# An FFT mixer on eight cores: one half of each softshrink goes from VectorE to ScalarE and GpSimd

## The chip, the cores and the metric

The kernel runs on the 8 cores of one Trainium2 chip. Every core works on its own images and nothing is exchanged between cores. The metric is the device time in microseconds (us) of the slowest core, as the median of runs. The engines are called PE (TensorE, the matmuls), DVE (VectorE), ACT (ScalarE), POOL (GpSimd) and SP (SyncE, which here only issues DMAs).

## The reference, cut to what matters

The input is `x` of shape (16, 32, 32, 384). The block that the change touches is the frequency mixer of the first layer, on the normalised `x`:

```python
h = jnp.einsum('bhwc,cm->bhwm', x, w_pw1)             # 384 -> 768 channels
bias = star_scale * jnp.maximum(h, 0.0) ** 2 + star_bias
f = jnp.fft.rfft2(bias, axes=(1, 2), norm='ortho')    # 32 x 17 frequencies, complex
xr, xi = f.real, f.imag                               # as 8 blocks of 96 channels
o1r = relu(xr @ w1[0] - xi @ w1[1] + b1[0]); o1i = relu(xi @ w1[0] + xr @ w1[1] + b1[1])
o2r = o1r @ w2[0] - o1i @ w2[1] + b2[0];     o2i = o1i @ w2[0] + o1r @ w2[1] + b2[1]
fc = softshrink(o2r, 0.01) + 1j * softshrink(o2i, 0.01)   # sign(v) * max(|v| - 0.01, 0)
y = jnp.fft.irfft2(fc, s=(32, 32), axes=(1, 2), norm='ortho') + bias
x = x + y @ w_pw2                                     # 768 -> 384 channels
```

A second layer follows (a gate over four stencils, then a 1x1 convolution), which needs the means of other images. So each core runs the mixer over NI = 6 images: four for the gate and two of its own.

## The kernel before, in words

The five engines have programs written by hand, each a fixed order of instructions that runs strictly in turn; semaphores are the only link between them. An engine whose next instruction waits holds back everything behind it. Nothing is reordered by a scheduler.

For each image `b` the program has these stages: the inverse transform of the image before (`inverse_cols`, `back`, `inverse_rows`), the first pointwise matmul (`pw1`), the forward transform (`transform` on PE, `fold_copy` on ACT, `fold` and `fold_even` on DVE, `fold_odd` on POOL), the two complex layers, and the second pointwise matmul (`pw2`, lines 667 to 669), which runs while the spectrum is still there.

The two complex layers run in UNITS = 8 units per image. A unit `v` is a pair of channel blocks and one half of the frequencies: even units have 288 columns, odd ones 256. PE does layer 1 of unit `u` and then layer 2 of unit `u - 1` in one step `u`, for `u` from 0 to 8; in step 8 there is only layer 2 of unit 7. ACT makes `mid` (line 918) and its rounded copy `mid_hi` (line 920); POOL makes the remainder `mid_lo` (line 1497); PE multiplies both (lines 632 to 634 and 645).

Layer 2 of a unit leaves four items in PSUM, `n = 4v` to `4v + 3`: first the real parts of two blocks, then the two imaginary ones. The residual is added in the frequency domain, so each item becomes softshrink(z) plus the spectrum. DVE does it in two instructions, in `shrunk`: the upper half with the spectrum (line 1081, max and add) and the lower half (line 1085, min and add). The second counts `soft_sb`. This happens in step `v + 2` of DVE's order.

Items lie in PSUM banks in turn. From item 16 on there are five: `l2_at(n) = (n - 16 + 4) % 5`. PE may write item `n` only after the item that had the bank before is finished (`freed_by(n)`, waited for on `soft_sb` in `layer2_x`). For the last unit this gives: item 28 after item 23, 29 after 24, 30 after 25, and 31 after 26. Items 24 to 27 are those of unit 6, and 26 is imaginary.

The finished spectrum `mix_soft` is split again into `mix_hi` (ACT, line 931, `mixed_hi`) and `mix_lo` (POOL, line 1504, `mixed_lo`), in groups of three tiles. Both engines do the groups of units 2 and 3 in steps 6 and 7 and those of units 7 and 6 after the last step. The first `pw2` matmuls need the groups of units 2 and 3.

Blocks 3 and 7 go to a buffer `last_soft` and are copied by DMA (`move_last`, line 516) into the free partitions of the other tiles. On SP these DMAs stand behind the ones of `move_spectrum` (line 508). In step 5 DVE does `real_columns` (lines 1092 to 1098), which waits for these pieces, and then `within` for the normalisation of the image before (lines 1141 to 1147); PE waits for that in step 5 with a small matmul (line 555, `group_mean`) between layer 2's matmuls.

Of the kernel before, what the change touches and what calls it, by code (L numbers as in the profile page):

```python
# [13 lines left out]
P = 128  # L14
# [16 lines left out]
LAM = 0.01  # L31
# [144 lines left out]
def build(nc, x, w_pw1, star, mlp1_in, mlp2_in, w_pw2, c1w, c1b, clw, clb, c2, gate_w, gate_b, tables, stencils, out, at):  # L176
    with ExitStack() as ctx:
# [3 lines left out]
        def sem(name):  # L181
            return ctx.enter_context(nc.semaphore(name))
# [140 lines left out]
        l1_ps, mid_sb, mid_hi_sb, mid_lo_sb = sem("l1_ps"), sem("mid_sb"), sem("mid_hi_sb"), sem("mid_lo_sb")  # L323
        w2_hi_sb, w2_sb = sem("w2_hi_sb"), sem("w2_sb")
        l2_ps, upper_sb, soft_sb = sem("l2_ps"), sem("upper_sb"), sem("soft_sb")
        mix_hi_sb, mix_sb = sem("mix_hi_sb"), sem("mix_sb")
        spec_moved = [[sem(f"spec_moved_{m}_{j}") for j in range(HT)] for m in range(2)]
        pieces_moved = [sem(f"pieces_moved_{half}") for half in range(2)]
# [79 lines left out]
        def soft_of(n):  # L408

            kb, half, part = item(n)  # L410
            if kb % HB == HT:
                lo, hi = SPLIT[half]
                return last_soft[half].rearrange("p (f r n) -> p f r n", r=2, n=H)[:, :, part]
            return half_of(mix_soft[tile_of(kb)], half)[0:BS, :, part]

        def last_of(m, half):

# [468 lines left out]
        def _(act):  # L886
# [25 lines left out]
            def hidden(b, u, i):  # L912
# [6 lines left out]
                act.wait_ge(mid_sb, 3 * UNITS * b + c + 1)  # L919
                fn(mid_hi[u // 4][:, u % 2, i, 0:hi - lo], mid[:, u % 2, i, 0:hi - lo], ACT.Copy).then_inc(mid_hi_sb, 1)  # L920

            def mixed_hi(b, v):

                m, half = v // 4, v % 2
                if half:
                    act.wait_ge(soft_sb, 4 * UNITS * b + soft_done(v))
                    act.wait_ge(pieces_moved[half], MOVED * (2 * b + m + 1))
                else:
                    act.wait_ge(real_sb, HT * (2 * b + m + 1))
                for tile, half in splits_of(v):  # L930
                    fn(kept_of(mix_hi[:, tile], half), kept_of(mix_soft[tile], half), ACT.Copy).then_inc(mix_hi_sb, 1)  # L931

            def w_pw2_upper(k):
                act.wait_ge(w_pw2_loaded, 16)
                fn(w_pw2_hi[:, k, :], w_pw2_in[:, k, :], ACT.Copy).then_inc(w_pw2_hi_sb, 1)
# [38 lines left out]
            def iteration(b):  # L974
                tail, more, own = b > 0, b < NI - 1, b - 1 - NGATE
                for n in range(2 * KC) if tail else ():
                    inverse_cols(b - 1, n)
                for n in range(NT):
                    relu(b, n)
                for t in range(1, NT, 2) if tail else ():  # L980
                    back(b - 1, t)
                for n in range(NT, 2 * NT):
                    relu(b, n)
                    for group in groups_beside(n) if tail else ():
                        fold_copy(b, *group)
                if not tail:
                    for n in range(NT, 2 * NT):
                        for group in groups_beside(n):
                            fold_copy(b, *group)
                    signed_weights()  # L990
                for u in range(UNITS + 1):
                    for group in group_of(u, 0):
                        fold_copy(b, *group)
                    if u < UNITS:
                        hidden(b, u, 0)
                        hidden(b, u, 1)
                        hidden(b, u, 2)
                    for group in group_of(u, 1):
                        fold_copy(b, *group)
                    if u in (6, 7):  # L1000
                        mixed_hi(b, u - 4)
                    if not tail and 1 <= u <= 2 * HT:
                        w_pw2_upper(u - 1)
                if own >= 0:
                    shifted(own, 0)
                    shifted(own, 1)
                if b == NGATE:
                    gate_exp()
                act.wait_ge(l2_ps, 4 * UNITS * (b + 1))
# [27 lines left out]
        def _(dve):  # L1037
# [32 lines left out]

            def shrunk(b, n):

                kb, half, part = item(n)
                lo, hi = SPLIT[half]
                z, into = l2_bank[l2_at(n)][0:BS, 0:hi - lo].rearrange("p (f n) -> p f n", n=H), soft_of(n)
                if n < 4:
                    ge(dve, pw2_ps, NP2 * b)
                if kb == HB + HT:
                    dve.wait_ge(pieces_moved[half], MOVED * (2 * b + 1))
                dve.wait_ge(l2_ps, 4 * UNITS * b + n + 1)  # L1080
                v.scalar_tensor_tensor(into, z, above_at[:, kb, part:part + 1],  # L1081
                                       spec[:, slot(kb), part, lo:hi].rearrange("p (f n) -> p f n", n=H),
                                       ALU.max, ALU.add).then_inc(upper_sb, 1)
                dve.wait_ge(upper_sb, 4 * UNITS * b + n + 1)
                v.scalar_tensor_tensor(into, z, below_at[:, kb, part:part + 1], into, ALU.min, ALU.add).then_inc(soft_sb, 1)  # L1085

            def real_columns(b, m):
# [185 lines left out]
            def layer2_biases():  # L1273

                dve.wait_ge(const_in, 16 * NCONST)
                v.tensor_scalar(below_at[:, :, :], bias2[:, :, :], -1.0, -LAM, ALU.mult, ALU.add)
                for m in range(2):
                    v.tensor_copy(bias2_tiles[0:BS, HT * m:HT * (m + 1), :], bias2[:, HB * m:HB * m + HT, :]).then_inc(bias2_read, 1)
                dve.wait_ge(bias2_read, 2)
                v.tensor_scalar(above_at[:, :, :], bias2[:, :, :], -1.0, LAM, ALU.mult, ALU.add).then_inc(bias2_step, 1)  # L1280
                for n, (lower, upper, raw) in enumerate(((w2x_lo, w2x_hi, w2x_raw), (w2y_lo, w2y_hi, w2y_raw))):
                    dve.wait_ge(w2_hi_sb, n + 1)
                    v.tensor_tensor(lower[:, :, :], raw, upper[:, :, :], ALU.subtract).then_inc(w2_sb, 1)

            def layer2_bias_rows():

                dve.wait_ge(bias2_step, 1)
                dve.wait_ge(spec_ps, 4 * HT)
                for kind in (1, 2):
                    v.tensor_scalar(bias_rows[:, :, kind], bias2_tiles[:, :, :].unsqueeze(3).to_broadcast([P, 2 * HT, 2, H]),  # L1290
                                    2.0, None, ALU.mult)
# [182 lines left out]
        def _(pool):  # L1474
# [16 lines left out]
            def hidden_lo(b, u):  # L1491

                lo, hi = SPLIT[u % 2]
                for i in range(3):
                    pool.wait_ge(mid_hi_sb, 3 * UNITS * b + 3 * u + i + 1)
                    at_ = (slice(0, P), u % 2, i, slice(0, hi - lo))
                    g.tensor_tensor(mid_lo[at_], mid[at_], mid_hi[u // 4][at_], ALU.subtract).then_inc(mid_lo_sb, 1)  # L1497

            def mixed_lo(b, v):

                before = HT * {2: 0, 3: 1, UNITS - 1: 2, UNITS - 2: 3}[v]
                for n, (tile, half) in enumerate(splits_of(v)):
# [12 lines left out]
            def iteration(b):  # L1515
# [90 lines left out]
```

## Time and profile before

| | us |
|---|---|
| median of 3 runs (882.0 to 882.72) | 882.28 |
| the profiled execution, its own time | 878.82 |
| span of its slowest core, core 2 | 876.6 |
| spans of all cores | 865.1 to 876.6 |

The profiled execution is 3.5 us shorter than the median of the runs; its span leaves 2.2 us around it. Times in the rows are us from the start of the span on core 2. The six images start their layer steps at about 66, 205, 335, 463, 595 and 724 us; they are called images 0 to 5 here. Image 0 has no image before it; images 4 and 5 carry parts of the second layer as well.

### The profile page before, as it was taken

Reading aid. Unit: us, or ns where it says so; the run is one execution under the profiler, and the core shown is the slowest. Engines: PE = TensorE matmul, PEld = TensorE weight load, DVE = VectorE, ACT = ScalarE, POOL = GpSimd, SP = SyncE. Lnnn points to the kernel's source line nnn. Section 1 sums busy time; section 2 is a strip of 40 time slices with the busy share of each in tenths; the row PEclk is TensorE's granted clock in tenths of the full one; section 3 lists DMA queues with packets and bytes.
Section 4 is the critical chain, followed back from the end, with each engine's and each line's share of the span. In section 5 each row is a group of like instructions: output and inputs, shape, how many; then the busy total and the mean of one; then the engine's idle time right before and its main releaser. Section 6 shows DMA issues by size and latency. Waiting matters only on the chain.

```text
span 876.6 us, 13763 instructions; the slowest of 8 cores (865.1 to 876.6 us)
## 1 busy us (share of the span) xinstructions
PE 807.9 (92%) x5114; PEld 693.1 (79%) x5114; DVE 566.0 (65%) x1442; ACT 316.4 (36%) x639; POOL 374.9 (43%) x551
## 2 busy tenths in 40 slices
PE   0969999999999999989999899999899999788986
PEld 0966769998769998769997669997679997566953
DVE  5474856477857477876377857377877377664364
ACT  2235541434441335432334432334442425332112
POOL 0354665246554246553345453345453346452200
PEclk9996999999979999999999979999999999969978
DMA  9510100200300100300200300200301100300003
GB/s 235 100 63 11 33 7 20 73 7 14 102 10 21 73 7 14 105 18 10 73 10 17 105 7 13 73 14 14 105 14 30 50 14 14 104 1 19 8 1 144
DMA packets 20006, 38.46 MB, mean 44 GB/s; under 512 B 8516, under 2 KB 9604, under 8 KB 19812
## 3 DMA queue, kind: packets, MB, share of 16 engines
q1 hardware_dynamic: 19940, 37.58, 15.4%
q8 instruction: 42, 0.69, 0.3%
q14 instruction: 24, 0.20, 0.1%
HBM read 24.39 MB, written 3.15 MB: 31 GB/s over the span
## 4 chain that ended last, share of the span: by engine, by line
PE 74%; DVE 16%; DMA 4%; issue 1%; ACT 1%; POOL 1%; SPq 1%; DVEq 0%; ACTq 0%
PE bank L602 8%; PE bank L580 6%; PE bank L667 6%; PE bank L569 6%; PE bank L570 6%; PE bank L571 6%; PE bank L668 6%; PE bank L669 6%; PE bank L612 4%; PE bank L712 4%; PE bank L645 3%; PE bank L736 3%; DMA mix_soft<-spec 3%; DVE mix_soft L1085 2%; DVE mix_soft L1081 2%; PE bank L723 2%
## 5 line engine op out<-in xcount | busy, mean ns | idle before, releaser
L1482 POOL TENSOR_TENSOR hid<-hid 128x384 f32<-128x384 f32 x96 | 85.5, 891 | 202.2 <-ACT hid L892 202.2
L1497 POOL TENSOR_TENSOR mid_lo<-mid,mid_hi 128x288 fp32r<-128x288 f32 (+1 forms) x144 | 109.3, 776 | 76.9 <-ACT mid_hi L920 75.4
L1504 POOL TENSOR_TENSOR mix_lo<-mix_soft,mix_hi 128x512 fp32r<-128x512 f32 x72 | 91.1, 1299 | 55.7 <-ACT mix_hi L931 55.7
L602 PE MATMUL bank<-spec,w 96*128 96x288 f32 (+1 forms) x384 | 108.3, 429 | 2.7 <-ACT spec L969 2.7
L569 PE MATMUL bank<-w_pw_hi,xn_hi 128*128 128x384 f32 x288 | 102.2, 355 | 8.2 <-DVE xn_lo L1169 8.2
L667 PE MATMUL bank<-w_pw_hi,mix_hi 128*128 128x384 f32 x288 | 99.7, 346 | 1.6 <-ACT xn_place L952 0.8
L570 PE MATMUL bank<-w_pw_lo,xn_hi 128*128 128x384 f32 x288 | 98.1, 341 | 0.0
L571 PE MATMUL bank<-w_pw_hi,xn_lo 128*128 128x384 f32 x288 | 98.0, 340 | 0.0
L668 PE MATMUL bank<-w_pw_lo,mix_hi 128*128 128x384 f32 x288 | 97.7, 339 | 0.0
L669 PE MATMUL bank<-w_pw_hi,mix_lo 128*128 128x384 f32 x288 | 97.6, 339 | 0.0
L892 ACT ACTIVATE hid<-bank 128x384 f32<-128x384 f32 x96 | 47.1, 491 | 134.5 <-PE bank L571 134.5
L1081 DVE SCALAR_TENSOR_TENSOR mix_soft<-bank,bias,spec 96x288 f32<-96x288 f32 (+1 forms) x144 | 70.2, 488 | 35.8 <-PE bank L645 35.7
L602 PEld LDWEIGHTS bank<-spec,w 96*128 96x128 f32 x384 | 75.0, 205 | 23.2 <-issue 9.3
L580 PE MATMUL bank<-tab,hid 128*128 128x136 f32 x576 | 83.6, 289 | 4.2 <-DVE mix L1058 4.2
L580 PEld LDWEIGHTS bank<-tab,hid 128*128 128x128 f32 x576 | 73.9, 192 | 16.3 <-issue 13.7
L1046 DVE TENSOR_TENSOR hid<-hid 128x384 f32<-128x384 f32 x48 | 27.8, 580 | 89.2 <-POOL hid L1482 89.2
L918 ACT ACTIVATE mid<-bank,bias1x 128x288 f32<-128x288 f32 (+1 forms) x96 | 46.7, 487 | 97.2 <-PE bank L602 96.7
L632 PE MATMUL bank<-mid_hi,w2x_hi 128*96 128x288 f32 (+1 forms) x192 | 63.3, 330 | 13.3 <-DVE spec L1085 8.5
L1085 DVE SCALAR_TENSOR_TENSOR mix_soft<-bank,below_at,mix_soft 96x288 f32<-96x288 f32 (+1 forms) x144 | 71.6, 497 | 5.1
L459 POOL TENSOR_TENSOR spec<-mix 128x136 f32<-128x136 f32 x72 | 34.2, 496 | 77.6 <-DVE mix L1058 77.6
L1056 DVE TENSOR_TENSOR mix<-bank,mix 128x272 f32<-128x272 f32 x72 | 31.4, 437 | 53.9 <-ACT mix L905 53.4
L920 ACT ACTIVATE mid_hi<-mid 128x288 fp32r<-128x288 f32 (+1 forms) x144 | 62.0, 430 | 4.6
(182 smaller groups left out, 1668.1 us busy)
## 6 DMA issues: line engine op xcount, KB each, us to landing
xin<-in_x SPq DMA_DIRECT2D x33, 512.0 KB, 5.5
spec<-spec SPq DMA_DIRECT2D x36, 136.0 KB, 2.3
mix_soft<-spec SPq DMA_DIRECT2D x36, 72.0 KB, 2.2
mix_soft<-spec SPq DMA_DIRECT2D x36, 64.0 KB, 2.0
x_last<-in_x SPq DMA_DIRECT2D x3, 512.0 KB, 5.5
out<-xin SPq DMA_DIRECT2D x6, 256.0 KB, 2.4
out<-x_last SPq DMA_DIRECT2D x6, 256.0 KB, 2.4
hid<-in_w_pw SPq DMA_DIRECT2D x3, 384.0 KB, 12.4
```

Source lines behind the costliest of these rows:

```text
L569: mm(o, hi, w_pw1_hi[:, k, cols], start=(k == 0), stop=False)
L570: mm(o, hi, w_pw1_lo[:, k, cols], start=False, stop=False)
L571: i = mm(o, xn_lo[:, k, t], w_pw1_hi[:, k, cols], start=False, stop=(k == KC - 1))
L580: i = mm(fold_banks(b, tile, parity)[t // 2][:, t % 2 * 2 * NFOLD:(t % 2 + 1) * 2 * NFOLD], hid_m[m][:, 2 * t + 1 - parity, j * P:(j + 1) ...
L602: t = mm(o, w1_of[r][:, kb, 0:P], spec[:, slot(kb), r, lo:hi], start=(r == 0), stop=(r == 1))
L667: mm(o, hi, w_pw2_hi[:, k, :], start=(k == 0), stop=False)
L668: mm(o, hi, w_pw2_lo[:, k, :], start=False, stop=False)
L669: t = mm(o, lo, w_pw2_hi[:, k, :], start=False, stop=(k == 2 * HT - 1))
L1081: v.scalar_tensor_tensor(into, z, above_at[:, kb, part:part + 1], spec[:, slot(kb), part, lo:hi].rearrange("p (f n) -> p f n", n=H), ALU.m ...
L1085: v.scalar_tensor_tensor(into, z, below_at[:, kb, part:part + 1], into, ALU.min, ALU.add).then_inc(soft_sb, 1)
L1497: g.tensor_tensor(mid_lo[at_], mid[at_], mid_hi[u // 4][at_], ALU.subtract).then_inc(mid_lo_sb, 1)
L1504: g.tensor_tensor(kept_of(mix_lo[tile], half), kept_of(mix_soft[tile], half), kept_of(mix_hi[:, tile], half), ALU.subtract).then_inc(mix_s ...
```

## The change

For the two imaginary items of a unit (`part` = 1) the first of DVE's two instructions is gone. In its place ACT writes `relu(z - (0.01 - b))` from PSUM into the target (new `upper_part`), and POOL adds the spectrum to it in place (new `joined`). DVE then only does the lower half, after waiting for POOL's `joined_sb`. Since relu(z - a) is max(z, a) - a, a constant is missing from the imaginary part, and two constants that are added later (`bias_rows`) are changed to make up for it. Real items stay as they were.

```diff
@@ act
+            def upper_part(b, n):
+                kb, part, z, into, _ = shrink_of(n)
...
+                act.wait_ge(l2_ps, 4 * UNITS * b + n + 1)
+                fn(into, z, ACT.Relu, bias=above_at[:, kb, part:part + 1]).then_inc(relu2_sb, 1)
@@ act, iteration
                 for u in range(UNITS + 1):
+                    for n in (4 * (u - 2) + 2, 4 * (u - 2) + 3) if u >= 2 else ():
+                        upper_part(b, n)
                     for group in group_of(u, 0):
                         fold_copy(b, *group)
...
+                for n in (4 * UNITS - 2, 4 * UNITS - 1):
+                    upper_part(b, n)
                 if own >= 0:
@@ dve
             def shrunk(b, n):
-                v.scalar_tensor_tensor(into, z, above_at[:, kb, part:part + 1],
-                                       spec[:, slot(kb), part, lo:hi].rearrange("p (f n) -> p f n", n=H),
-                                       ALU.max, ALU.add).then_inc(upper_sb, 1)
-                dve.wait_ge(upper_sb, 4 * UNITS * b + n + 1)
+                kb, part, z, into, behind = shrink_of(n)
+                if part:
+                    dve.wait_ge(joined_sb, imaginary(b, n))
+                else:
...
+                    v.scalar_tensor_tensor(into, z, above_at[:, kb, part:part + 1], behind, ALU.max, ALU.add).then_inc(upper_sb, 1)
+                    dve.wait_ge(upper_sb, imaginary(b, n))
                 v.scalar_tensor_tensor(into, z, below_at[:, kb, part:part + 1], into, ALU.min, ALU.add).then_inc(soft_sb, 1)
@@ pool
+            def joined(b, n):
+                into, behind = shrink_of(n)[3:5]
+                pool.wait_ge(relu2_sb, imaginary(b, n))
+                g.tensor_tensor(into, into, behind, ALU.add).then_inc(joined_sb, 1)
@@ pool, iteration
                 for u in range(1, UNITS):
+                    for n in (4 * (u - 2) + 2, 4 * (u - 2) + 3) if u >= 2 else ():
+                        joined(b, n)
                     if 2 <= u <= HT + 1:
                         fold_odd(b, HT + u - 2)
...
                     if u in (2 + 4, 3 + 4) and u < UNITS:
                         mixed_lo(b, u - 4)
+                for u in (UNITS, UNITS + 1):
+                    for n in (4 * (u - 2) + 2, 4 * (u - 2) + 3):
+                        joined(b, n)
                 mixed_lo(b, UNITS - 1)
                 mixed_lo(b, UNITS - 2)
```

What the order of the instructions is now is shown at two places. On POOL, from the `mixed_lo` group of unit 2 in step 6 to that of unit 3 in step 7 of image 1 and the first group after it, before the change (`mix_lo_53` to `_55` are the tiles of the first channel half, `_56` to `_58` of the second; `gst` is the small power for the normalisation):

```order
L1504 TENSOR_TENSOR mix_lo_55<-mix_soft_61,mix_hi 128x512
L1513 TENSOR_TENSOR gst<-gst,small 128x1
L1497 TENSOR_TENSOR mid_lo<-mid,mid_hi_52 128x256 x3
L1504 TENSOR_TENSOR mix_lo_53<-mix_soft_59,mix_hi 128x512
L1504 TENSOR_TENSOR mix_lo_54<-mix_soft_60,mix_hi 128x512
L1504 TENSOR_TENSOR mix_lo_55<-mix_soft_61,mix_hi 128x512
L1504 TENSOR_TENSOR mix_lo_56<-mix_soft_62,mix_hi 128x512
```

and after it (line 1528 is `joined`; 1535 is `mixed_lo`, 1522 `hidden_lo`, 1544 the power):

```order
L1535 TENSOR_TENSOR mix_lo_55<-mix_soft_61,mix_hi 128x512
L1528 TENSOR_TENSOR mix_soft_62<-mix_soft_62,spec 96x8x32
L1528 TENSOR_TENSOR mix_soft_63<-mix_soft_63,spec 96x8x32
L1544 TENSOR_TENSOR gst<-gst,small 128x1
L1522 TENSOR_TENSOR mid_lo<-mid,mid_hi_52 128x256 x3
L1535 TENSOR_TENSOR mix_lo_53<-mix_soft_59,mix_hi 128x512
L1535 TENSOR_TENSOR mix_lo_54<-mix_soft_60,mix_hi 128x512
L1535 TENSOR_TENSOR mix_lo_55<-mix_soft_61,mix_hi 128x512
L1528 TENSOR_TENSOR spec<-spec 96x9x32
L1528 TENSOR_TENSOR mix_soft_64<-mix_soft_64,spec 96x9x32
L1528 TENSOR_TENSOR spec<-spec 96x8x32
L1528 TENSOR_TENSOR mix_soft_64<-mix_soft_64,spec 96x8x32
```

The two additions of unit 5 (items 22 and 23) now stand behind the group of unit 2, and those of unit 6 (items 26 and 27, the ones with 96x9x32) behind the group of unit 3. On DVE, the four items of unit 6 in step 8 of the same image, before (`spec` is the target of blocks 3 and 7, which lies in the spectrum's memory):

```order
L1081 SCALAR_TENSOR_TENSOR spec<-bank,bias,spec 96x9x32
L1085 SCALAR_TENSOR_TENSOR spec<-bank,below_at,spec 96x9x32
L1081 SCALAR_TENSOR_TENSOR mix_soft_64<-bank,bias,spec 96x9x32
L1085 SCALAR_TENSOR_TENSOR mix_soft_64<-bank,below_at,mix_soft_64 96x9x32
L1081 SCALAR_TENSOR_TENSOR spec<-bank,bias,spec 96x9x32
L1085 SCALAR_TENSOR_TENSOR spec<-bank,below_at,spec 96x9x32
L1081 SCALAR_TENSOR_TENSOR mix_soft_64<-bank,bias,spec 96x9x32
L1085 SCALAR_TENSOR_TENSOR mix_soft_64<-bank,below_at,mix_soft_64 96x9x32
```

and after (line 1107 is the upper half, 1109 the lower):

```order
L1107 SCALAR_TENSOR_TENSOR spec<-bank,bias,spec 96x9x32
L1109 SCALAR_TENSOR_TENSOR spec<-bank,below_at,spec 96x9x32
L1107 SCALAR_TENSOR_TENSOR mix_soft_64<-bank,bias,spec 96x9x32
L1109 SCALAR_TENSOR_TENSOR mix_soft_64<-bank,below_at,mix_soft_64 96x9x32
L1109 SCALAR_TENSOR_TENSOR spec<-bank,below_at,spec 96x9x32
L1109 SCALAR_TENSOR_TENSOR mix_soft_64<-bank,below_at,mix_soft_64 96x9x32
```

The third and fourth items keep one instruction each, and that one waits for POOL.

## Rows read from the trace of the kernel before

**Rows 1.** The page, part 1: busy us (share of the span) and instructions by engine.
```profile
PE 807.9 (92%) x5114; PEld 693.1 (79%) x5114; DVE 566.0 (65%) x1442; ACT 316.4 (36%) x639; POOL 374.9 (43%) x551
```

**Rows 2.** Waits of PE from 200 to 800: us in total, times, longest us.
```profile
PE bank L555 <- DVE gst L1147: 15.7, 5, 7.2
PE bank L632 <- DVE spec L1085: 7.7, 15, 2.0
```

**Rows 3.** Groups by form: busy us, mean ns of one, idle time before and its releaser.
```profile
L1497 POOL TENSOR_TENSOR mid_lo<-mid,mid_hi 128x288 fp32r<-128x288 f32 x72 | 57.5, 817 | 55.4 <-ACT mid_hi L920 55.4
...
L1497 POOL TENSOR_TENSOR mid_lo<-mid,mid_hi 128x256 fp32r<-128x256 f32 x72 | 52.0, 736 | 21.6 <-ACT mid_hi L920 20.1
...
L1085 DVE SCALAR_TENSOR_TENSOR mix_soft<-bank,below_at,mix_soft 96x288 f32<-96x288 f32 x72 | 37.0, 514 | 2.6
L1081 DVE SCALAR_TENSOR_TENSOR mix_soft<-bank,bias,spec 96x288 f32<-96x288 f32 x72 | 36.3, 504 | 7.7 <-PE bank L645 7.7
...
L918 ACT ACTIVATE mid<-bank,bias1x 128x288 f32<-128x288 f32 x48 | 24.0, 500 | 55.6 <-PE bank L602 55.5
```

**Rows 4.** Timeline of POOL, image 4, steps 6 and 7: start, us, instruction.
```profile
641.05 3.74 POOL L1504 TENSOR_TENSOR mix_lo<-mix_soft,mix_hi 128x512 fp32r<-128x512 f32 x3
...
645.26 2.13 POOL L1497 TENSOR_TENSOR mid_lo<-mid,mid_hi 128x256 fp32r<-128x256 f32 x3
647.35 3.75 POOL L1504 TENSOR_TENSOR mix_lo<-mix_soft,mix_hi 128x512 fp32r<-128x512 f32 x3
```

**Rows 5.** Timeline of PE, image 4, step 8: the first matmul of item 31.
```profile
650.52 0.33 PE L632 MATMUL bank<-mid_hi,w2x_hi 128*96 128x256 f32 x1 [0.41 <-DVE spec L1085]
```

**Rows 6.** The same two engines in image 2: POOL's group of unit 3, PE's item 31.
```profile
388.19 3.74 POOL L1504 TENSOR_TENSOR mix_lo<-mix_soft,mix_hi 128x512 fp32r<-128x512 f32 x3
...
391.01 0.33 PE L632 MATMUL bank<-mid_hi,w2x_hi 128*96 128x256 f32 x1 [0.41 <-DVE spec L1085]
```

**Rows 7.** The same in image 3: POOL's groups of units 2 and 3, PE's item 31.
```profile
512.97 3.73 POOL L1504 TENSOR_TENSOR mix_lo<-mix_soft,mix_hi 128x512 fp32r<-128x512 f32 x3
...
519.87 3.75 POOL L1504 TENSOR_TENSOR mix_lo<-mix_soft,mix_hi 128x512 fp32r<-128x512 f32 x3
...
523.72 0.33 PE L632 MATMUL bank<-mid_hi,w2x_hi 128*96 128x256 f32 x1 [0.41 <-DVE spec L1085]
```

**Rows 8.** The same in image 0, from step 7, with the first matmul of pw2.
```profile
126.64 1.60 POOL L1497 TENSOR_TENSOR mid_lo<-mid,mid_hi 128x256 fp32r<-128x256 f32 x2 [0.92 <-ACT mid_hi L920]
...
131.16 3.75 POOL L1504 TENSOR_TENSOR mix_lo<-mix_soft,mix_hi 128x512 fp32r<-128x512 f32 x3
...
133.07 0.33 PE L632 MATMUL bank<-mid_hi,w2x_hi 128*96 128x256 f32 x1 [0.41 <-DVE spec L1085]
...
135.05 0.41 PE L667 MATMUL bank<-w_pw_hi,mix_hi 128*128 128x384 f32 x1 [0.53 <-POOL mix_lo L1504]
```

**Rows 9.** The same in image 5: POOL's group of unit 3, PE's item 31.
```profile
786.27 4.63 POOL L1504 TENSOR_TENSOR mix_lo<-mix_soft,mix_hi 128x512 fp32r<-128x512 f32 x3
...
791.60 0.50 PE L632 MATMUL bank<-mid_hi,w2x_hi 128*96 128x256 f32 x1 [0.41 <-DVE spec L1085]
```

**Rows 10.** Timelines of PE, SP and DVE in image 3, steps 4 and 5.
```profile
494.96 0.33 PE L632 MATMUL bank<-mid_hi,w2x_hi 128*96 128x256 f32 x1 [0.41 <-DVE mix_soft L1085]
...
494.66 6.16 SPq L516 DMA_DIRECT2D mix_soft<-spec  x6
...
500.81 0.52 DVE L1092 TENSOR_TENSOR spec<-mix_soft 128x64 f32<-128x64 f32 x1 [0.88 <-DMA mix_soft<-spec]
...
503.41 0.38 PE L555 MATMUL bank<-gst,tab 128*128 128x3 f32 x2 [2.19 <-DVE gst L1147]
```

**Rows 11.** Windows: us, busy PE, PEld, DVE, ACT, POOL; granted clock; DMA share; GB/s.
```profile
387.00:400.00 13.00, 11.79 (x73) 10.45 (x72) 11.42 (x33) 2.56 (x6) 5.81 (x6) 0.87 0.15 34
504.00:515.00 11.00, 11.00 (x52) 7.43 (x48) 4.08 (x10) 4.39 (x9) 4.37 (x5) 0.53 0.01 1
635.00:646.00 11.00, 11.00 (x79) 8.14 (x80) 8.16 (x18) 7.44 (x17) 7.32 (x9) 1.00 0.01 1
```

More of the change, by code:

```diff
@@ L325, in build @@
         l2_ps, upper_sb, soft_sb = sem("l2_ps"), sem("upper_sb"), sem("soft_sb")
+        relu2_sb, joined_sb = sem("relu2_sb"), sem("joined_sb")
         mix_hi_sb, mix_sb = sem("mix_hi_sb"), sem("mix_sb")
@@ L414, in soft_of, with shrink_of, imaginary @@
             return half_of(mix_soft[tile_of(kb)], half)[0:BS, :, part]
+        def shrink_of(n):
+            kb, half, part = item(n)
+            lo, hi = SPLIT[half]
+            z = l2_bank[l2_at(n)][0:BS, 0:hi - lo].rearrange("p (f n) -> p f n", n=H)
+            return kb, part, z, soft_of(n), spec[:, slot(kb), part, lo:hi].rearrange("p (f n) -> p f n", n=H)
+        def imaginary(b, n):
+            return 2 * (UNITS * b + n // 4) + n % 2 + 1
         def last_of(m, half):
@@ L920, in hidden @@
                 fn(mid_hi[u // 4][:, u % 2, i, 0:hi - lo], mid[:, u % 2, i, 0:hi - lo], ACT.Copy).then_inc(mid_hi_sb, 1)
+            def upper_part(b, n):
+                kb, part, z, into, _ = shrink_of(n)
+                if n < 4:
+                    ge(act, pw2_ps, NP2 * b)
+                if kb == HB + HT:
+                    act.wait_ge(pieces_moved[n // 4 % 2], MOVED * (2 * b + 1))
+                act.wait_ge(l2_ps, 4 * UNITS * b + n + 1)
+                fn(into, z, ACT.Relu, bias=above_at[:, kb, part:part + 1]).then_inc(relu2_sb, 1)
             def mixed_hi(b, v):
@@ L1071, in shrunk @@
             def shrunk(b, n):
[L1073 to L1080, printed above, removed]
-                v.scalar_tensor_tensor(into, z, above_at[:, kb, part:part + 1],
-                                       spec[:, slot(kb), part, lo:hi].rearrange("p (f n) -> p f n", n=H),
-                                       ALU.max, ALU.add).then_inc(upper_sb, 1)
-                dve.wait_ge(upper_sb, 4 * UNITS * b + n + 1)
+                kb, part, z, into, behind = shrink_of(n)
+                if part:
+                    dve.wait_ge(joined_sb, imaginary(b, n))
+                else:
+                    if n < 4:
+                        ge(dve, pw2_ps, NP2 * b)
+                    if kb == HB + HT:
+                        dve.wait_ge(pieces_moved[n // 4 % 2], MOVED * (2 * b + 1))
+                    dve.wait_ge(l2_ps, 4 * UNITS * b + n + 1)
+                    v.scalar_tensor_tensor(into, z, above_at[:, kb, part:part + 1], behind, ALU.max, ALU.add).then_inc(upper_sb, 1)
+                    dve.wait_ge(upper_sb, imaginary(b, n))
                 v.scalar_tensor_tensor(into, z, below_at[:, kb, part:part + 1], into, ALU.min, ALU.add).then_inc(soft_sb, 1)
@@ L1279, in layer2_biases @@
                 dve.wait_ge(bias2_read, 2)
-                v.tensor_scalar(above_at[:, :, :], bias2[:, :, :], -1.0, LAM, ALU.mult, ALU.add).then_inc(bias2_step, 1)
+                v.tensor_scalar(above_at[:, :, 0], bias2[:, :, 0], -1.0, LAM, ALU.mult, ALU.add)
+                v.tensor_scalar(above_at[:, :, 1], bias2[:, :, 1], -LAM, None, ALU.add).then_inc(bias2_step, 1)
                 for n, (lower, upper, raw) in enumerate(((w2x_lo, w2x_hi, w2x_raw), (w2y_lo, w2y_hi, w2y_raw))):
@@ L1289, in layer2_bias_rows @@
                 for kind in (1, 2):
-                    v.tensor_scalar(bias_rows[:, :, kind], bias2_tiles[:, :, :].unsqueeze(3).to_broadcast([P, 2 * HT, 2, H]),
-                                    2.0, None, ALU.mult)
+                    v.tensor_scalar(bias_rows[:, :, kind, 0], bias2_tiles[:, :, 0:1].to_broadcast([P, 2 * HT, H]), 2.0, None, ALU.mult)
+                    v.tensor_scalar(bias_rows[:, :, kind, 1], bias2_tiles[:, :, 1:2].to_broadcast([P, 2 * HT, H]), LAM, None, ALU.add)
                 i = v.tensor_scalar(bias_rows[:, :, 0], bias2_tiles[:, :, 0:1].unsqueeze(3).to_broadcast([P, 2 * HT, 2, H]),
```

## The prediction

> **What bounds the kernel now.** The first view is the table of busy time by engine [rows 1]: PE is busy for 92% of the span, DVE for 65%, POOL for 43%, ACT for 36%. So PE sets the time, and a change elsewhere counts only through what PE waits for. The second view is therefore PE's own waits [rows 2]. Over five images they are two: 15.7 us for `within` on DVE (the matmul of line 555), and waits of line 632, the first matmul of an item of layer 2, for a softshrink (7.7 us in the larger of its groups). The third view is the timeline around those waits.
>
> In step 8 PE has no layer 1 to do, so items 29, 30 and 31 each wait for the softshrink of items 24, 25 and 26; the rows of item 31 show the 0.41 us left of each such wait [rows 5 to 9]. Behind item 31 come the last matmuls of layer 2 and then pw2, so a delay of item 31 delays the rest of the image. Until now item 26 was DVE's own work. What the reader is to look for on POOL is that in steps 6 and 7 of images 2 and 4 the rows follow one another without a gap: the `mix_lo` group of unit 2 ends at 644.8, the `mid_lo` of unit 7 starts at 645.26, and the group of unit 3 ends at 651.10, which is later than PE's start of item 31 at 650.52 [rows 4, 5]. POOL is idle for more than half of the span, but not there.
>
> **The change, part by part.** It removes 96 of the 192 instructions of line 1081 (6 images, 16 imaginary items each). At 0.504 us for 288 columns [rows 3] that is at most 48 us of DVE. It adds 96 relus on ACT. The nearest row is line 918, also a relu from PSUM to SBUF with as many columns, 0.50 us [rows 3]. And it adds 96 additions on POOL. The trace shows none with this operand in place; the nearest rows are `mid_lo`, the same number of columns, two operands in SBUF: 0.82 us for 288 and 0.74 for 256 as single means [rows 3], 2.13/3 = 0.71 back to back [rows 4]. I take 0.71 for 256 and 0.77 for 288 columns.
>
> *Steps 2 to 5.* Here the new instructions are covered. A pair of imaginary items is ready when PE ends a unit of layer 2; ACT then waits for the first pair of layer 1's matmuls anyway, and two relus take 2 x 0.5 us of that wait. POOL's two additions fit before `fold_odd`. DVE comes to the imaginary items later than POOL finishes them, because two real items and the folds stand before them. So nothing becomes late, and DVE is earlier: in step 4 item 15 waited for item 11 until 494.96 [rows 10], and with items 10 and 11 one instruction shorter each (2 x 0.5) it can start 1.1 us sooner. That gain does not last. In step 5 PE waits for `within` until 503.41; this follows `real_columns`, which waits for the pieces' DMA until 500.81, and that DMA was issued at 494.66 [rows 10]. In SP's order it stands behind a DMA of `move_spectrum` that waits for POOL's `fold_odd`, which the change leaves where it was. So PE only waits 1.1 us longer there: 3.3 us in place of 2.2. I count 0; the bounds are 0 and -1.1 us in each of images 1 to 5.
>
> *Steps 6 to 8.* Now POOL's order decides. The additions of items 22 and 23 stand behind the group of unit 2, and those of items 26 and 27 behind the group of unit 3. Where POOL has no gap, the first two push that group back by 2 x 0.71 = 1.42 us. Item 26 is then added in 0.77, DVE's lower half takes 0.51 [rows 3], and two semaphore hops of about 0.05 make 0.6 of it. So item 31 starts at the end of the group + 1.42 + 0.77 + 0.6.
>
> - Image 4: 651.10 + 2.79 = 653.9, against 650.52 [rows 4, 5]: 3.4 us late.
> - Image 2: 388.19 + 3.74 + 2.79 = 394.7, against 391.01 [rows 6]: 3.7 us.
> - Image 3: here step 6 ran at the lower clock, and POOL had gaps. From the end of the group of unit 2 at 516.70: 1.42 + 0.5 (the power; in image 4 it lies between 644.79 and 645.26) + 2.13 + 3.75 + 0.77 + 0.6 = 525.9, against 523.72 [rows 7]: 2.2 us. Image 1 has the same pattern: 2.3 us.
> - Image 0: the group of unit 3 ends at 134.91, and the gap of 0.92 before the `mid_lo` of unit 7, with a smaller one behind it, takes up most of the push (I leave 0.1): item 31 at 134.91 + 0.1 + 0.77 + 0.6 = 136.4, against 133.07. But pw2 already waited for POOL, the last 0.53 us before 135.05 [rows 8]. Without that wait it would have followed item 31 by 135.05 - 0.53 - 133.07 = 1.45 us, so now it moves by 136.4 + 1.4 - 135.05 = 2.7 us.
> - Image 5: 786.27 + 4.63, a push of 1.1 and 1.4 give 793.4, against 791.60 [rows 9]: 1.8 us.
>
> The sum is 16.1 us. Behind item 31 nothing gives it back: DVE finishes item 30 about 0.5 us earlier against PE than before, but the second halves of pw2 were not waiting for it.
>
> The price of one addition is the weakest number. Its bounds are 0.5 us (DVE's instruction of the same shape) and 0.82 (the single `mid_lo`), three in a row, so 1.5 to 2.5 us in place of 2.2: 12 to 18 us in all. The Trainium skill (GPSIMD Engine Reference, section 3.1, Elementwise) puts a float32 `tensor_tensor` on GpSimd at 1.96 times its time on VectorE; on DVE's 0.50 that is an estimate of 1.0 us an addition, by which the sum would be about 5 us larger. The rows here give 0.82/0.50 = 1.6, and I go by the rows.
>
> *The clock.* PE's granted clock was 0.53 in step 6 of image 3, after its wait at 503.41, and 1.00 in image 4 [rows 11], with the same wait; so these waits sometimes bring the clock to its lower level, 1.2 GHz. The first costs 11 x 0.47 = 5.2 us. Where pw2 began after step 8 in image 2 it was 0.87 over 13 us, 1.7 us [rows 11]. The change makes both waits longer, by 1.1 us and by 2 to 4 us. A low step 6 also lets POOL catch up (2.2 in place of 3.5 us), so a further one is worth 5.2 - 1.3 = 3.9 us. Core 2 had two of the four (images 1 and 3) and a low start of pw2 in images 2 and 4. I count one more of the first kind and two of the second: 3.9 + 3.4 = 7.3 us. Bounds: none, and all (two and three more), 12.9 us.
>
> Against the profiled execution: 878.8 + 16.1 + 7.3 = 902.2. The median of the runs is 3.5 us above it, so 906 us.
>
> **The rivals.**
>
> *Every image falls to the lower clock in both places.* For it: the waits grow by half and more. Against it: the same wait fell low only in some of the images. 882.3 + 16.1 + 12.9 = 911 us. The Trainium skill (TensorE: Matmul & The Clock Gate, section What's actually happening) says that the throttled state is the default and that activity releases it; by that rule longer idle time can only add low stretches, and it speaks against this change. The trace agrees as far as it shows low stretches behind waits only.
>
> *The clock stays as it is.* POOL's queue alone: 882.3 + 16.1 = 898 us.
>
> *The relief of DVE decides, and the kernel is faster.* The place is step 4, price -1.1 us in five images: 882.3 - 5.5 = 877 us. It needs two things. The wait of step 5 must shrink too, though its DMA was issued by another wait. And the addition of item 26 must be done before PE asks: POOL would have to come to it 1.4 us (0.77 + 0.6) before 650.5, at 649.1, while it is in the group of unit 3 until 652.5. If both POOL groups were not in front, that would hold; they are.
>
> *The change moves work but not time.* DVE loses 48 us of busy time and PE never needed them, or the additions are as short as DVE's and part of step 4's gain stays: 16.1 falls towards 12 - 5.5 = 6.5 us, so about 889 us. This needs both bounds at once.
>
> **How the numbers follow.** The forecast, 906 us with its own range of 899 to 910, has 0.50. All low: 0.20. Clock unchanged: 0.17. Little moved: 0.03. Faster: 0.06. No change: 0.04. The range reaches from 890 (below the unchanged clock with the shorter additions, 894) to 918 (all low, with additions of 1.0 us, is 916), and leaves out the last cases. A measurement of this kernel can tell 0.2%, 1.8 us, from no change. Faster 0.06, same 0.04, slower 0.90.
>
> **What would show it.** In the changed profile DVE's busy time falls by 45 to 48 us, ACT's rises by as much and POOL's by 68 to 78, with 0.7 to 0.85 us an addition. In images 2 and 4 POOL has no gap from the first addition of step 7 to the one of item 27, the row of item 31 on PE is preceded by a wait of 2 us or more for DVE's lower half, itself behind POOL, and PE's wait at line 555 in step 5 grows to about 3.3 us. I am wrong if item 31 does not wait longer than before (then the reading of POOL's order fails), if the wait of step 5 does not grow (then the DMA was not what set it), or if the time grows with item 31 on time (then it is the clock or ACT alone, for instance a `mid` that waits behind the relus).

## The result, and the profile after

The changed kernel is slower: 902.9 us in the median of the undisturbed runs (901.2 to 905.6), 1.023 times the kernel before, interval 1.020 to 1.027, or about 20 us. Three of its six runs fell into a slower state in which one half of the chip shows a lower clock; all ratios here leave such runs out. Where two kernels are compared in parts, the numbers are means over the eight cores of their profiled runs: spans 872.1 before and 894.0 after, PE's waits in all 62.5 and 79.7 us, granted clock 0.957 and 0.943. So of 21.9 us of span 17.2 are waits of PE. The other 4.7 are PE's busy time, which grew by 4.8 us for the same instructions at the lower clock.

Part 1 of the page after (core 1), busy us, share and instructions; [rows 1] has it of before:

```profile
PE 815.8 (91%) x5114; PEld 700.4 (78%) x5114; DVE 544.7 (60%) x1349; ACT 357.8 (40%) x735; POOL 444.9 (49%) x647
```

ACT has 41 us more than in [rows 1], POOL 70 us more, but DVE only 21 us less (20 against the same core before), though 46.8 us of its work were taken away. Something else on DVE has become longer. PE's waits, core 2 as in [rows 2], the same images (200 to 815 us): in total, times, longest:

```profile
PE bank L643 <- DVE spec L1109: 17.7, 9, 5.2
PE bank L566 <- DVE gst L1171: 14.3, 5, 7.1
...
PE bank L761 <- DVE pool_in L1204: 1.6, 1, 1.6
```

The larger group of the waits for softshrinks (line 643, formerly 632) went from 7.7 to 17.7 us. The wait of step 5 (line 566, formerly 555) fell on this core from 15.7 to 14.3; in the mean of the eight cores it grew, from 14.8 to 16.3 over the five images. A third wait is new, for `pool_in`.

Two pictures stand behind the first of them. The timeline of image 2 on core 2, POOL, DVE and PE, answers to [rows 6]; a bracket is the idle time before the row and what ended it:

```profile
392.58 3.72 POOL L1535 TENSOR_TENSOR mix_lo<-mix_soft,mix_hi 128x512 fp32r<-128x512 f32 x3
...
396.26 0.78 POOL L1528 TENSOR_TENSOR spec<-spec 96x288 f32<-96x288 f32 x1
...
397.08 0.51 DVE L1109 SCALAR_TENSOR_TENSOR spec<-bank,below_at,spec 96x288 f32<-96x288 f32 x1 [2.49 <-POOL spec L1528]
397.74 0.50 PE L643 MATMUL bank<-mid_hi,w2x_hi 128*96 128x256 f32 x1 [2.08 <-DVE spec L1109]
```

This is the forecast: item 26 is added (line 1528) behind unit 3's `mix_lo` group, DVE waits 2.49 us for it, and item 31 starts after 2.08 us of waiting. The same place on core 1, the slowest:

```profile
398.85 2.15 POOL L1522 TENSOR_TENSOR mid_lo<-mid,mid_hi 128x256 fp32r<-128x256 f32 x3
398.94 7.24 DVE L1204 TENSOR_SCALAR pool_in<-mv,gst 128x3 f32<-128x3 f32 x1
400.92 3.74 POOL L1535 TENSOR_TENSOR mix_lo<-mix_soft,mix_hi 128x512 fp32r<-128x512 f32 x3
404.58 0.82 POOL L1528 TENSOR_TENSOR spec<-spec 96x288 f32<-96x288 f32 x1
405.32 0.82 POOL L1528 TENSOR_TENSOR mix_soft<-mix_soft,spec 96x288 f32<-96x288 f32 x1
406.09 0.50 DVE L1107 SCALAR_TENSOR_TENSOR spec<-bank,bias,spec 96x288 f32<-96x288 f32 x1
...
407.28 0.50 PE L643 MATMUL bank<-mid_hi,w2x_hi 128*96 128x256 f32 x1 [6.54 <-DVE spec L1109]
```

Here POOL goes through eight instructions without a gap, and an instruction of DVE on 128 x 3 numbers takes 7.24 us: it ends when POOL's last one ends. The real item 24 stands behind it on DVE, and PE waits 6.54 us before item 29. By then item 26 has been added (the row at 404.58), and item 31 waits for nothing. So there are two possible causes, POOL's order and a held-up DVE, in one and the same stretch; how much each costs the profile alone does not tell.

How regular the second is, the view of that one line shows (ns, least, median and most of four), before and after, both on core 1:

```profile
L1180 DVE TENSOR_SCALAR pool_in<-mv,gst x4: 403/696/699, 256.8 to 641.6; 128x3 f32<-128x3 f32 x4
```
```profile
L1204 DVE TENSOR_SCALAR pool_in<-mv,gst x4: 2066/4510/7236, 265.8 to 664.8; 128x3 f32<-128x3 f32 x4
```

Over the eight cores it took 0.28 to 0.80 us before and 0.69 to 7.24 after, and it ended within 0.1 us of the end of a POOL instruction each time. In images 1 to 3 of the changed kernel PE waited 1 us or more before item 29 in just those 22 of 24 cases in which it took 2 us or more.

### The profile page after: what moved, and what is told of

It is laid out like the page before. It is cut to its first block, busy times and chain, and to the rows that moved or that the text cites. A ratio compares the mean times of both kernels' runs of the same rounds, so it can differ in the third digit from the quotient of the medians.

```text
span 901.1 us, 13862 instructions; the slowest of 8 cores (886.8 to 901.1 us)
## 1 busy us (share of the span) xinstructions
PE 815.8 (91%) x5114; PEld 700.4 (78%) x5114; DVE 544.7 (60%) x1349; ACT 357.8 (40%) x735; POOL 444.9 (49%) x647
## 4 chain that ended last, share of the span: by engine, by line
PE 74%; DVE 9%; POOL 7%; DMA 4%; issue 2%; ACT 2%; SPq 1%; DVEq 0%; ACTq 0%
PE bank L613 8%; PE bank L591 7%; PE bank L678 6%; PE bank L580 6%; PE bank L581 6%; PE bank L582 6%; PE bank L680 6%; PE bank L679 6%; PE bank L623 5%; PE bank L723 4%; PE bank L656 3%; POOL mix_lo L1535 3%; PE bank L747 3%; DMA mix_soft<-spec 2%; PE bank L734 2%
## 5 line engine op out<-in xcount | busy, mean ns | idle before, releaser
L1535 POOL TENSOR_TENSOR mix_lo<-mix_soft,mix_hi 128x512 fp32r<-128x512 f32 x72 | 90.1, 1287 | 26.5 <-ACT mix_hi L952 26.5
L643 PE MATMUL bank<-mid_hi,w2x_hi 128*96 128x288 f32 (+1 forms) x192 | 65.2, 339 | 24.9 <-DVE spec L1109 23.6
L591 PEld LDWEIGHTS bank<-tab,hid 128*128 128x128 f32 x576 | 73.9, 191 | 16.3 <-issue 13.7
L1528 POOL TENSOR_TENSOR mix_soft<-mix_soft,spec 96x288 f32<-96x288 f32 (+1 forms) x72 | 53.7, 759 | 50.7 <-ACT mix_soft L941 50.7
L1109 DVE SCALAR_TENSOR_TENSOR mix_soft<-bank,below_at,mix_soft 96x288 f32<-96x288 f32 (+1 forms) x144 | 69.0, 494 | 15.5 <-POOL mix_soft L1528 12.4
L643 PEld LDWEIGHTS bank<-mid_hi,w2x_hi 128*96 128x96 f32 x192 | 33.7, 176 | 42.7 <-issue 36.9
L580 PEld LDWEIGHTS bank<-w_pw_hi,xn_hi 128*128 128x128 f32 x288 | 55.1, 191 | 9.9 <-issue 8.2
```

The costliest lines, as they stand in the source:

```text
L580: mm(o, hi, w_pw1_hi[:, k, cols], start=(k == 0), stop=False)
L591: i = mm(fold_banks(b, tile, parity)[t // 2][:, t % 2 * 2 * NFOLD:(t % 2 + 1) * 2 * NFOLD], hid_m[m][:, 2 * t + 1 - parity, j * P:(j + 1) ...
L643: mm(o, w2x_hi[:, kb, cols], upper, start=True, stop=False)
```

## The experiments

All ratios are to runs of the kernel before on the same chip, alternating; the other columns are means over the eight cores of one profiled run, in us (for before, the run shown ahead). "Softshrinks" are PE's waits at the first matmul of an item of layer 2, "step 5" those at the group mean, "pw2" those at its first matmul. Of "step 5", 2.6 us in every run are those of the first and the last image, which lie outside step 5.

| kernel | ratio, 95% interval | softshrinks | step 5 | pw2 | span | clock |
|---|---|---|---|---|---|---|
| before | 1 | 12.7 | 17.4 | 1.6 | 872.1 | 0.957 |
| changed | 1.023 (1.020 to 1.027) | 25.7 | 18.9 | 1.1 | 894.0 | 0.943 |
| 1 pool_in on GpSimd | 1.027 (1.020 to 1.034) | 29.5 | 19.5 | 1.1 | 896.6 | 0.943 |
| 2 item 26 first | 1.014 (1.005 to 1.023) | 11.7 | 19.7 | 11.4 | 886.3 | 0.952 |
| 3 both edits | 1.017 (1.009 to 1.025) | 11.9 | 18.7 | 12.4 | 883.0 | 0.955 |
| 4 units 0 to 3 | 1.000 (0.997 to 1.003) | 8.1 | 19.5 | 2.1 | 869.5 | 0.955 |
| 5 units 0 to 5 | 1.020 (1.014 to 1.027) | 16.3 | 19.4 | 2.3 | 889.3 | 0.945 |
| 6 units 6 and 7 | 1.023 (1.018 to 1.027) | 25.1 | 17.1 | 1.1 | 892.6 | 0.943 |
| 7 ScalarE's relus alone | 1.000 (0.997 to 1.003) | 12.6 | 16.2 | 1.8 | 868.5 | 0.961 |
| 8 additions alone | 1.034 (1.028 to 1.040) | 26.5 | 12.5 | 1.8 | 898.4 | 0.938 |
| 9 additions, pool_in on GpSimd | 1.013 (1.009 to 1.017) | 16.4 | 11.7 | 6.1 | 883.5 | 0.949 |
| 10 within first | 0.968 (0.964 to 0.972) | 15.2 | 2.6 | 1.6 | 846.3 | 0.974 |
| 11 units 0 to 3, within first | 0.962 (0.958 to 0.966) | 11.3 | 2.6 | 2.2 | 838.1 | 0.979 |

**1. pool_in on GpSimd.**

```diff
-  pool_means(b - 1)                      # VectorE, step 7
+  g.tensor_scalar(pool_in[:, :, b - 1], mv[:, :, 0], group_avg, group_rstd, subtract, mult)   # GpSimd, behind rstd
```

> The changed kernel with one edit: the small instruction that writes pool_in (128 x 3, step 7 of images 1 to 4) runs on GpSimd right behind rstd instead of on VectorE. In the changed kernel VectorE's row of it took 2.0 to 7.2 us in place of 0.3 to 0.8, and it always ended where an instruction of POOL ended. Held-up theory: while POOL goes from instruction to instruction without a gap, VectorE's instruction is kept waiting, and with it the real item 24 behind it, so that PE waits before item 29. Then this edit takes the waits of 3 to 6.5 us before item 29 away in images 1 to 4; item 31 still waits for item 26 behind the mix_lo group of unit 3, 2 to 3.7 us, so PE's waits for softshrinks fall from about 25 to about 18 to 21 us a core, and the time from 903 to 896 to 900. Queue theory (only the place of the additions in POOL's order matters): the waits keep their sum, 901 to 905, since POOL has one more instruction of some 0.5 us in step 7.

905.5 us, no gain: the waits before item 29 went, and those before item 31 came back in their place, 29.5 us in all. Taking the held-up instruction away alone is worth nothing. This speaks for the queue, but not against the held-up instruction, if either alone is enough.

**2. Item 26 first, and 3. both edits.**

```diff
-  mixed_lo(b, 3)
   for n in (26, 27): joined(b, n)
+  mixed_lo(b, 3)
```

> The changed kernel with POOL's additions of items 26 and 27 moved ahead of the mix_lo group of unit 3. Queue theory: item 26 is then added as soon as ScalarE has its upper part, item 31 starts on time or within 1 us of it, and PE's waits for softshrinks fall by the 1.7 to 3.7 us of item 31 in images 0, 3 and 5; the mix_lo group of unit 3 ends 1.6 us later, which pw2 may feel by up to 1 us an image. Held-up theory: POOL now has a pause before item 26 (it waits for ScalarE), so the pool_in instruction ends after 2.1 us at most, and the waits before item 29 go as well. Both together: 886 to 893 us. If the queue theory alone holds, 893 to 898; if neither, 901 to 905.

> Both edits: pool_in on GpSimd and items 26 and 27 ahead of unit 3's mix_lo group. If the pause that the second edit makes already lets VectorE's instruction through, this is as fast as the second edit alone within 2 us (886 to 893). If the held-up instruction is a cost of its own, it is 3 to 8 us faster than each edit alone. What is left against the kernel before (882) is then the push of the mix_lo groups and of the mid_lo of unit 7 by the additions of items 18, 19, 22 and 23, and the clock.

896.3 and 895.9 us, short of the gain expected of both causes together (886 to 893). PE's waits for softshrinks fall to 11.7, below those of before: in images 0 to 4 items 29 and 31 wait 1.0 us at most. In run 2 pool_in took 0.7 to 1.4 us. It ended with the first or the second `mid_lo` of unit 7, ahead of the pause that POOL now makes for item 26, so the pause is not shown to be what let it through. But most of the gain is lost again at pw2. PE's waits in run 2, core 3:

```profile
PE bank L678 <- POOL mix_lo L1535: 11.0, 5, 2.5
PE bank L643 <- DVE spec L1109: 9.0, 6, 6.7
```

The first row, about 2 us in each of five images, is unit 3's group, now behind two additions. POOL is the bound of this stretch in both orders: what was moved out of the softshrinks' way stands in the way of pw2. The second row's 6.7 is image 5, where three larger DVE instructions (`normed_x1`) stand in place of pool_in.

**4. Units 0 to 3, and 5. units 0 to 5.** Imaginary items from there on keep VectorE's two instructions, with the constants that belong to them.

```diff
+  spread_out = lambda n: n % 4 >= 2 and n // 4 < 4      # 6 in the second
-  if part:
+  if spread_out(n):
       dve.wait_ge(joined_sb, imaginary(b, n))
```

> Only the imaginary items of units 0 to 3 (items up to 15) go by the three engines; items 18, 19, 22, 23, 26, 27, 30 and 31 keep VectorE's two instructions, with the constants that fit them. POOL has no addition after step 5. Theory of the record: steps 2 to 5 are covered, and the 1.1 us gained in step 4 is either lost again in step 5 (then 880 to 884, no change) or, as the traces of the changed kernel suggest (the wait for within stayed at 1.7 to 2.1 us), kept: 5 images x 1.1 us = 5.5 us faster, 875 to 879. A rival that puts the loss on ScalarE's relus or on an addition anywhere says slower, 886 or more: half of the 20 us.

> The imaginary items of units 0 to 5 go by the three engines; items 26, 27, 30 and 31 stay VectorE's own, with the constants that fit them. POOL still adds items 18, 19, 22 and 23 in steps 6 and 7, so the mix_lo groups and the mid_lo of unit 7 are pushed as in the changed kernel, but item 26 no longer passes POOL. If it is item 26's place behind the group of unit 3 that costs, item 31 is on time, PE's waits for softshrinks stay at 8 to 13 us a core, pw2 waits 2 to 6 us in all for the pushed groups, and the time is 881 to 888. If the push of POOL's order by itself costs (through mid_lo of unit 7, or through VectorE's held-up instruction), it is 893 or more.

The first makes no difference (880.9 us): half of the change is free. Its waits for softshrinks are 4.6 us shorter, which is step 4's gain, and 2.1 us of that come back in step 5. The second is as slow as the whole change (899.8), although item 26 is VectorE's own there. So a late item 26 is not needed for the loss. The four additions in steps 6 and 7 are enough. How they cost, the view of pool_in (core 5) and the waits show: in images 1 to 3 of the eight cores PE waited 1 us or more before item 29 in just those 14 of 24 cases in which pool_in took 2 us or more.

```profile
L1212 DVE TENSOR_SCALAR pool_in<-mv,gst x4: 697/2598/4522, 261.9 to 660.9; 128x3 f32<-128x3 f32 x4
```

**6. Units 6 and 7 alone**, with `n // 4 >= 6` in the same place.

> The opposite: only items 26, 27, 30 and 31 go by the three engines. POOL has no addition ahead of unit 3's mix_lo group, which ends as early as in the kernel before; item 26 is added behind it. By the record's terms without the push of 1.42, item 31 is 2.3 us late in image 2 (391.93 + 1.37 against 391.01), 2.0 in image 4, 2.6 in image 0 (at pw2), 1.3 to 1.4 in images 1 and 3 and 0.7 in image 5: 10 us of the 16, so PE's waits for softshrinks rise from 12.7 to about 22 us a core and the time to 889 to 895. If the place of item 26 is harmless, 881 to 884.

899.3 us, as slow again and slower than the 889 to 895 expected, now without a held-up instruction (pool_in at most 0.88 us on the eight cores). Image 2 on core 5, POOL and PE:

```profile
396.77 3.75 POOL L1552 TENSOR_TENSOR mix_lo<-mix_soft,mix_hi 128x512 fp32r<-128x512 f32 x3
...
400.48 0.78 POOL L1545 TENSOR_TENSOR spec<-spec 96x288 f32<-96x288 f32 x1
...
401.95 0.50 PE L649 MATMUL bank<-mid_hi,w2x_hi 128*96 128x256 f32 x1 [1.76 <-DVE spec L1117]
```

The queue alone costs as much time as the whole change. Steps 7 and 8 have 12.4 us more waiting in layer 2 than before; the terms without the push had said 10. All of PE's waits grew by 11.5 us, less than the 17.2 of the changed kernel, and the other 9.1 us of span came with the lower clock.

**7. ScalarE's relus alone.**

```diff
+  fn(into, z, ACT.Relu, bias=above_at[:, kb, part:part + 1]).then_inc(relu2_sb, 1)   # ScalarE, in the kernel before
+  dve.wait_ge(relu2_sb, ...)                                                         # ahead of VectorE's two
```

> The kernel before with ScalarE's 96 relus added: each writes its item's softshrink tile ahead of VectorE, whose two instructions wait for it and write over it, so nothing is taken off VectorE and POOL has nothing more to do. Covered theory: 880 to 885 us, no change. The rival that the relus hold up the mid instructions behind them on ScalarE: two of 0.5 us in seven steps of six images, up to 42 us, and at least a few us (888 or more).

880.4 us, ratio 1.000. The relus and the wait for them are covered everywhere.

**8. The additions alone, and 9. the same with pool_in on GpSimd.** Both add in images 1 to 4 only, on a tile that nobody reads and that is cleared once an image; ScalarE waits at the end of an image for the last addition.

```diff
+  pool.wait_ge(l2_ps, 4 * UNITS * b + n + 1)
+  g.tensor_tensor(into, into, into, ALU.add)       # into: a tile that nobody reads
```

> The kernel before with GpSimd's additions of the same size and place, in images 1 to 4, on a tile that nobody reads; no softshrink waits for them (and one clearing of that tile an image, in step 2). POOL's steps 6 and 7 then run without a gap, so VectorE's pool_in should take 2 us or more again in place of 0.3 to 0.8. Queue theory: that costs PE little, since item 26 is VectorE's own; the mix_lo groups end some 2 to 3 us later and pw2 waits 1 to 2 us in each of four images: 884 to 890 us. Held-up theory: item 24 waits behind pool_in, and PE's waits before item 29 come back, 3 to 6 us in images 1 to 4: 893 to 900.

> The run with the additions alone once more, with the pool_in instruction on GpSimd behind rstd, so that VectorE has no instruction there that POOL could hold up. Held-up theory: PE's waits of 4.9 to 6.7 us before item 28 or 29 in images 1 to 4 go, PE's waits for softshrinks fall from 26.5 to 12 to 15 us a core, pw2 waits 1 to 2 us in each of four images for the later mix_lo groups instead, and the time falls from 912 to 882 to 892. If what costs is POOL's load in some other way (the mid_lo of unit 7 that ends later, a shared memory), it stays above 903.

No softshrink waits for these additions, and the kernel is the slowest of all, 911.7 us, beyond the 893 to 900 expected. Image 2, core 7:

```profile
392.60 6.97 DVE L1183 TENSOR_SCALAR pool_in<-mv,gst 128x3 f32<-128x3 f32 x1 [1.44 <-POOL gst L1529]
...
394.60 3.70 POOL L1520 TENSOR_TENSOR mix_lo<-mix_soft,mix_hi 128x512 fp32r<-128x512 f32 x3
398.26 1.29 POOL L1513 TENSOR_TENSOR xn_place<-xn_place 96x288 f32<-96x288 f32 x2
400.69 0.50 PE L633 MATMUL bank<-mid_hi,w2x_hi 128*96 128x256 f32 x1 [6.74 <-DVE spec L1088]
```

With pool_in on GpSimd the same additions cost 891.0 us: 21 us less, from moving four instructions of 128 x 3 numbers. So the held-up instruction alone also costs as much time as the whole change. What is left over before (11 us) is 2.5 us of waits and a lower clock, which was not followed further. Both runs also wait 1.1 us more before item 13 in images 1 to 4, behind DVE, and less in step 5, so the additions move more than pool_in.

**10. within first, and 11. the same with units 0 to 3.**

```diff
+  if u == 5: within(b - 1, gm2_ps, small_bank, step2, chain2)
   if u == 5: real_columns(b, 0)
-  if u == 5: within(b - 1, gm2_ps, small_bank, step2, chain2)
```

> The kernel before with VectorE's four instructions of within ahead of real_columns in step 5, instead of behind it. Theory of the record: PE's wait in step 5 is set by the pieces' transfers through real_columns; within itself needs only the group mean of step 4. Then the waits of 1.7 to 2.3 us in images 1 to 4 and of 5 to 7 us in image 5 go to 0.5 us or less: 10 to 14 us faster, and up to 5 us more from PE's clock in step 6, 862 to 872. Rival: something else is just as late (the mid_lo of unit 5, the softshrinks behind), and the wait moves on: 876 to 882.

> The imaginary items of units 0 to 3 by the three engines, and within ahead of real_columns. If step 4's gain of about 0.9 us an image was given back in step 5 only because within stood behind the pieces' transfers, this is faster than within first alone, by 3 to 5 us (4.5 us in PE's waits for softshrinks), some 857 to 868. If the gain is given back elsewhere, both are the same within 2 us.

852.3 and 845.9 us, a larger gain than expected. PE's wait of step 5 is gone from all images, 14.8 us a core. In run 10 3.1 us of it came back before item 21 of image 5, so PE's waits in all fell by 12.5 us; another 13.3 us of span came with the higher clock (0.974). The stretch behind that matmul in image 3, core 2, against the 0.53 of [rows 11] (clock is the third number from the right):

```profile
492.00:503.00 11.00, 11.00 (x80) 8.12 (x79) 9.31 (x30) 7.20 (x16) 7.19 (x9) 1.00 0.03 8
```

In the kernel before, 19 of 32 such stretches (images 1 to 4, eight cores) were below 1.00; here none. The last run is the fastest kernel of this study. It is 8.2 us of span ahead of the run without the three engines (the intervals of their ratios overlap a little), 3.9 of it in PE's waits for softshrinks: step 4's gain, which is kept once step 5 no longer takes it back.

## Why the prediction was right in sum, and where it was not

The time came out at 902.9 us, against the 906 forecast. Its steps:

*What the parts cost.* The addition was right: 0.73 us (256 columns) and 0.79 (288) in the mean of core 2, against 0.71 and 0.77 taken. The estimate of 1.0 us by the Trainium skill (GPSIMD Engine Reference, section 3.1, Elementwise) was too long for the rows here: 0.79 to DVE's 0.50 is 1.6. DVE's instruction was taken away at 46.8 us, but DVE's busy time did not fall by 45 to 48, as forecast: 32.5 on core 2 and 20 on core 1, since held-up instructions count as busy (pool_in 16 us more on core 1). ACT's rose by 41 us, also less than forecast.

*Steps 2 to 5.* That the new instructions are covered there was right (runs 4 and 7), and item 15 did start sooner: the two waits of step 4, 0.82 us an image, are gone. The step that failed is "PE only waits 1.1 us longer there: 3.3 us". Timelines of SP, DVE and PE in image 3, core 2, answering to [rows 10]:

```profile
501.44 4.64 SPq L527 DMA_DIRECT2D mix_soft<-spec  x6
...
505.76 0.23 DVE L1116 TENSOR_TENSOR spec<-mix_soft 128x64 f32<-128x64 f32 x1 [0.80 <-DMA mix_soft<-spec]
...
508.60 0.38 PE L566 MATMUL bank<-gst,tab 128*128 128x3 f32 x2 [1.73 <-DVE gst L1171]
```

Measured from PE's group mean of step 4 (at 495.37 before, 501.03 now), the pieces' DMA was issued 1.1 us later, so PE's gain was there. But the three 72 KB pieces of this image landed 3.0 us after their issue (median) instead of 4.9, and PE waited less than before; over images 1 to 4 of the eight cores they landed after 3.2 instead of 3.7. The 2.19 us of the one image that was read was a case of a late transfer. In 13 of the 32 places of the kernel before the same wait was 1.7 to 1.8 with no wait for the DMA at all, since DVE came to `real_columns` no sooner, and in each of them one of its instructions was held up by a `mid_lo` (0.75 to 0.78 us in place of 0.21). So the wait has two causes of about the same length, and the mean over images 1 to 4 grew by 0.2 us (2.0 to 2.2), not 1.1; in image 5 it grew by 0.8. That `within` waits there only through its place behind `real_columns` was right (run 10).

*Steps 6 to 8.* The mechanism was right but not the only one. The additional waits in layer 2 of steps 7 and 8, at pool_in's matmul and at pw2, mean of eight cores, against the forecast:

| image | 0 | 1 | 2 | 3 | 4 | 5 | sum |
|---|---|---|---|---|---|---|---|
| forecast | 2.7 | 2.3 | 3.7 | 2.2 | 3.4 | 1.8 | 16.1 |
| measured | 2.8 | 2.8 | 3.9 | 3.4 | 2.4 | 4.1 | 19.4 |

The sign "item 31 is preceded by a wait of 2 us or more, behind POOL" holds in image 0 and in images where pool_in took about 2 us; elsewhere the wait sits before item 29 and, in image 4, at pool_in's own matmul. What failed is the assumption, nowhere written down, that DVE's other instructions keep their durations while POOL runs without a gap. It is why image 5, with `normed_x1` at 1.2 to 6.3 us over the eight cores in place of 0.8 to 1.8, lost twice the forecast; in run 6, where it took 1.2 at most, layer 2 lost 2.2 us there. Elsewhere it hardly shows in the sum, because the two causes overlap: each alone costs as much time as the whole (runs 6 and 8), either one taken away leaves it (runs 1 and 5), both taken away remove it from layer 2 (runs 2 and 3, but for image 5). That the times are so alike is in part chance: PE's waits in all grew by 9.6, 11.5 and 11.7 us in runs 5, 6 and 8, against 17.2, and the rest went with a lower clock than before (0.938 to 0.945), for which no cause was shown.

*The clock.* Forecast 7.3 us, measured 4.7 as span less waits. The part of step 6 (3.9) did not come: 18 of 32 stretches below 1.00 after, 19 before, as the wait ahead of them hardly grew. The part of pw2 did: its first 13 us were below 1.00 in 37 of 48 cases, against 13 before, mean 0.938 against 0.980, 0.55 us in each of six images, 3.3 against the 3.4 forecast.

*The sum.* 19.4 us in steps 6 to 8, less the 4.3 gained in step 4 and plus 1.6 at the group means, are 16.7 of the 17.2 us of waits; the forecast had 16.1 from steps 6 to 8 alone. A term too small, a gain not counted and a clock term too large nearly cancel, so the nearness of the time is partly luck. The rival that DVE's relief decides was wrong for this kernel, but run 11 shows the relief is real.

## What to carry to other kernels

Before work is moved to an engine with free time, look at the stretch where its result is waited for, not at the share of the span: POOL had 57% of the span free, and in steps 6 and 7 of images 2 and 4 none. Where two causes can each explain a wait, taking one away proves nothing if the other stands behind it; put each alone into the kernel before. And the cheapest gain here was not in the change at all: one short chain of instructions that the bound engine waits for stood behind a wait for a DMA that it did not need, and the higher clock gave back about as much (13.3 us) as the waits (12.5).

## What the runs showed of the hardware

A VectorE instruction whose operands all lie in SBUF can be held while GpSimd goes from one instruction to the next: 128 x 3 numbers took 0.28 to 0.8 us in the kernel before and up to 7.24 after, with its end at the end of a POOL instruction. The softshrink's instructions, which read one operand from PSUM, kept their 0.46 to 0.52 us in the kernels before and after; `real_columns`, SBUF alone, went from 0.21 to 0.78 in step 5 where a `mid_lo` ran, with its end 0.1 us behind that of the `mid_lo`. The Trainium skill (SBUF — State Buffer, section SBUF: two separate sides) says that GpSimd and a VectorE instruction that runs in a mode with two ports, or has two inputs in SBUF, share a pair of ports as an exclusive lock, which the first to start keeps for its whole instruction while the other fully blocks. The trace agrees with a block of this kind, though that a port is what held pool_in was not tested, and the hold outlasted one instruction: it lasted through three (2.1 us), five (4.5), six (5.7) and eight (7.2) of POOL's. Why three `mid_lo` in a row let it through after the first in the kernel before (0.70 us), after two in run 2 (1.4) and mostly not after the change was not settled.

Short waits cost PE more than their length here: with the waits of about 2 us in images 1 to 4 taken away (and one of 5 to 8 in image 5), the granted clock of the 11 us behind rose from 0.53 to 1.00 in image 3 of core 2 and was below 1.00 in none of 32 places instead of 19, and of 25.8 us of span gained in run 10 only 12.5 were waits.
